# Attention layers of a four-layer graph network on one core: two sets of fourth-layer keys, fourth-layer queries loaded by halves, the last batch's queries in the tile ring, adjacency tiles of the second layer streamed, other due times

## The chip, the cores and the metric

The kernel runs on one core of one Trainium2 chip. The metric is the device time of one execution in microseconds (us), as the median of several executions.

## The reference, cut to what matters

For eight batches of 1024 nodes with 128 features, four layers follow each other, each with a residual and a layer normalisation. All use one 1024 x 1024 adjacency.

```python
x = _layernorm(x + L0(x, adj, prior=adj))   # 8 heads, leaky_relu(src + dst) + beta * log(adj + eps), masked softmax over nodes
x = _layernorm(x + L1(x, adj))              # 1 head, leaky_relu(src + dst), masked softmax
x = _layernorm(x + L2(x, adj))              # 4 heads, q k v, scores clipped to +-10, softmax within chunks of 128 nodes
x = _layernorm(x + L3(x, adj))              # 4 heads, q k v, masked softmax over all 1024 nodes
```

The fourth layer (L3) is the one that the title speaks of; the code calls it layer 3, and the third it calls layer 2:

```python
q = (x @ wq.T + bq).reshape(b, n, H, HD).transpose(0, 2, 1, 3)
k = (x @ wk.T + bk).reshape(b, n, H, HD).transpose(0, 2, 1, 3)
v = (x @ wv.T + bv).reshape(b, n, H, HD).transpose(0, 2, 1, 3)
scores = jnp.einsum('bhnd,bhmd->bhnm', q, k) / jnp.sqrt(jnp.float32(HD))
scores = jnp.where(adj[None, None] == 0, -jnp.inf, scores)
attn = jax.nn.softmax(scores, axis=-1)
```

## The kernel before, in words

**A planner writes every engine's order.** The work is cut into named stages: `stages` gives each a due time (`Times`, with the constants at the head of the file) and the stages it needs, and `in_turn` lets each engine take, of what is ready, the stage with the smallest due time. It holds back nothing until its due time, so due times only rank the stages. The result is a fixed order for each of PE, DVE, ACT, POOL and SP. SP issues nearly all DMAs, one after the other, and a DMA that waits for a semaphore holds back those behind it. A batch b has due times shifted by `SLOT` from those of batch b - 1, so several batches are under way at once, each in another layer.

**The first two layers.** `mul` (L1162, DVE) builds one tile of 128 source nodes x 1024 nodes for one head in `ring`, which has 8 tiles; 64 of them make a batch. `gmm` (L1431, PE) sums four of them against the values. In the second layer `l1` (L1327, DVE, two instructions) multiplies by `present`, the 0/1 adjacency, eight tiles of which stay in memory for all batches; `l1mm` (L1486, PE) sums the tile. `ring` is used by these two layers alone.

**The last two layers.** Queries and keys are projected on PE (`q`, `k`, L1494), split into a high and a low half-precision part (`hi` on ACT, `lo` on DVE L1334), stored in DRAM (`part`, SP L857, buffer `parts_d`) and loaded back stacked on 96 partitions (`stack`, SP L871, three DMAs each into `qs` and `ks`). A unit of either layer is 128 keys x 512 queries x 4 heads, 16 units to a batch: `sc` (L1524 scores and L1525, which adds the mask; PE), `ex` (L1067, the exponential on ACT, into one of two `pair` buffers) and `av` (L1550, PE). The third layer also clips on POOL (L905), sums each chunk (`den`, L1532), takes the reciprocal on ACT through `den_log` (`rc`, L1078 and L1080) and multiplies on DVE (`mu`, L1380). The units of all batches form one fixed sequence: third layer of b + 2, fourth layer of b + 1, third layer of b + 3, and so on.

**The maxima.** Before its units, the fourth layer of a batch runs 32 stages `mx` (L1508, two matmuls of 128 queries x 512 keys each), each followed by `mxr` on DVE (L1352, mask and row maximum) and `mxe` on ACT (L1043, exponential and its sum). When all are through, `mln` (L1050, ACT), `mto` (L1359, DVE), `mt` (L1514, PE), `mrw` (L1038, ACT), `mrl` (L1364, DVE) and `mrd` (L880, two small DMAs into two more rows of `qs`) hand the row constants to the units. The mask rows come through two buffers (`absrow`, L829).

**What holds the maxima back.** There is one `qs` and one `ks` for the fourth layer. `stack` waits for the last score matmul of the fourth layer of the batch before, in the planner and in SP's code:

```python
if b:
    for h in range(4):
        sp.wait_ge(*filled(("sc", l, b - 1, 2 * NT - 1, h)))
```

and the first `mx` waits for both: `pe.wait_ge(s_stack[3], 96 * (b + 1))`.

## Time and profile before

| what | value |
|---|---|
| median of 3 runs | 2026.35 us (2018.26 to 2029.87) |
| the profiled execution, time / span | 2021.18 us / 2019.4 us |
| mean granted TensorE clock | 0.942 |
| PE busy, matmuls | 1725.2 us (85%) |
| DVE busy | 1632.0 us (81%) |
| ACT busy | 1169.6 us (58%) |
| POOL busy | 544.6 us (27%) |
| DMA, mean | 105 GB/s |

Times in the rows below are microseconds from the start of the span. A busy PE is not PE at its peak, since matmuls overlap in its pipeline; a clock of 1.00 is 2.4 GHz, and 0.50 is 1.2 GHz. What bounds a stretch is read from that stretch, not from the shares of the whole span.

### The profile page before, as it was taken

The numbers are of one execution on the slowest core, as the hardware profiler recorded it, in microseconds if no ns is written. First come the engines' busy times: TensorE is split into PE (matmuls) and PEld (weight loads), VectorE is DVE, ScalarE is ACT, GpSimd is POOL, SyncE is SP. The second block draws the span as 40 slices with busy tenths as digits, with TensorE's granted clock in tenths as the row PEclk, the third lists the DMA queues.
The fourth block names the chain that finished last, engine by engine and source line by source line (L and its number), as shares of the span: only waits on it lengthen the run. The fifth ranks groups of instructions, "written<-read, shape, count | busy, mean of one in ns | idle before, by whom it ended". The sixth has DMA issues, their size and how long they took to land. (4 is left out here: it accounts for less than half of the span.)

```text
span 2019.4 us, 30551 instructions
## 1 busy us (share of the span) xinstructions
PE 1725.2 (85%) x10360; PEld 668.7 (33%) x10360; DVE 1632.0 (81%) x2819; ACT 1169.6 (58%) x2115; POOL 544.6 (27%) x405
## 2 busy tenths in 40 slices
PE   4566779868989889998999889999989899989877
PEld 1124225323423334333433333333433343322312
DVE  7998898999999789978999799978997776265361
ACT  5011234426655666557665766557665777698685
POOL 0000234413340244204340245104340343154000
PEclk9777889989999999999999999999999999999959
DMA  8242631452254322642155313542152303210210
GB/s 306 87 148 74 187 116 63 147 171 86 68 157 150 92 60 92 183 147 69 58 157 168 86 57 104 174 137 70 47 166 97 89 16 95 74 48 17 63 52 11
DMA packets 142649, 211.43 MB, mean 105 GB/s; under 512 B 9824, under 2 KB 86112, under 8 KB 142496
## 3 DMA queue, kind: packets, MB, share of 16 engines
q1 hardware_dynamic: 141344, 205.29, 33.7%
q10 hardware_dynamic: 1152, 4.19, 0.5%
q8 instruction: 84, 1.38, 0.3%
q14 instruction: 69, 0.57, 0.1%
HBM read 169.22 MB, written 40.11 MB: 104 GB/s over the span
## 5 line engine op out<-in xcount | busy, mean ns | idle before, releaser
L1067 ACT ACTIVATE pair<-psX 128x512 f32<-128x512 f32 x1024 | 546.7, 600 | 249.5 <-PE psX L1525 249.0
L1162 DVE SCALAR_TENSOR_TENSOR ring<-rho,cj,edges 128x1024 f32<-128x1024 f32 x448 | 602.4, 1391 | 16.3 <-PE psX L1431 7.5
L905 POOL TENSOR_SCALAR pair<-pair 128x1024 f32<-128x1024 f32 x256 | 315.5, 1239 | 732.8 <-ACT pair L1067 732.4
L1524 PE MATMUL psX<-qs,ks 96*128 96x512 f16 (+1 forms) x1024 | 396.6, 387 | 36.1 <-ACT pair L1067 9.5
L1525 PE MATMUL psX<-absent,identb 128*128 128x512 fp8e4 x1024 | 393.5, 384 | 0.0
L1352 DVE CUSTOM_DVE_ANT_0 psX<-psX,absrow 128x1024 f32<-128x1024 f32 x256 | 309.5, 1235 | 58.4 <-PE psX L1508 58.4
L1431 PE MATMUL psX<-ring,vp 128*32 128x512 f32 x2048 | 285.4, 679 | 73.2 <-DVE ring L1162 69.9
L1043 ACT ACTIVATE psX<-psX,mcol 128x1024 f32<-128x1024 f32 x256 | 278.4, 1088 | 102.4 <-DVE mcol L1352 101.5
L1550 PE MATMUL psX<-pair,vals 128*32 128x512 f32 x2048 | 275.0, 608 | 2.4 <-ACT pair L1067 1.6
L1524 PEld LDWEIGHTS psX<-qs,ks 96*128 96x128 f16 (+1 forms) x1024 | 100.2, 98 | 394.4 <-issue 175.1
L915 POOL TENSOR_TENSOR U<-U,chunk 128x512 f32<-128x512 f32 x112 | 166.2, 1484 | 211.6 <-DVE chunk L1380 210.3
L1508 PE MATMUL psX<-ks,qs 96*128 96x512 f16 x512 | 166.0, 419 | 51.0 <-DMA ks<-parts_d 21.5
L1532 PE MATMUL psX<-pair,ones 128*32 128x512 f32 x1024 | 142.7, 631 | 28.1 <-POOL pair L905 22.2
L922 POOL TENSOR_TENSOR xb<-xb,bo 128x1024 f32<-128x1024 f32 x16 | 43.7, 2732 | 424.7 <-DMA xb<-xs_d 424.7
L1078 ACT ACTIVATE den_log<-psX,consts 128x512 f32<-128x512 f32 x128 | 88.4, 691 | 105.6 <-PE psX L1532 105.4
L1431 PEld LDWEIGHTS psX<-ring,vp 128*32 128x32 f32 x2048 | 58.8, 118 | 243.9 <-issue 119.5
L1486 PE MATMUL psX<-U,ring 128*128 128x129 f32 x1024 | 126.6, 278 | 10.7 <-ACT psX L1043 6.5
L1486 PEld LDWEIGHTS psX<-U,ring 128*128 128x128 f32 x1024 | 124.3, 194 | 24.6 <-issue 9.5
L1525 PEld LDWEIGHTS psX<-absent,identb 128*128 128x128 bf16 x1024 | 101.2, 99 | 72.1 <-issue 9.4
L1327 DVE SCALAR_TENSOR_TENSOR ring<-rho,cj,present 128x512 f32<-128x512 f32 x128 | 108.7, 899 | 1.3 <-PE psX L1486 1.3
L1508 PEld LDWEIGHTS psX<-ks,qs 96*128 96x128 f16 x512 | 38.6, 100 | 180.4 <-ACT psX L1043 86.0
L1380 DVE TENSOR_TENSOR chunk<-psX,rden 128x512 f32<-128x512 f32 x112 | 76.0, 682 | 22.1 <-PE psX L1550 16.1
(143 smaller groups left out, 1578.8 us busy)
## 6 DMA issues: line engine op xcount, KB each, us to landing
edges<-edge_d SPq DMA_DIRECT2D x112, 512.0 KB, 3.4
rho<-rows_d SPq DMA_DIRECT2D x64, 512.0 KB, 4.8
absrow<-absent_d SPq DMA_DIRECT2D x64, 256.0 KB, 2.6
xb<-xs_d SPq DMA_DIRECT2D x32, 512.0 KB, 4.1
parts_d<-hilo SPq DMA_DIRECT2D x32, 512.0 KB, 3.1
xs_d<-xb SPq DMA_DIRECT2D x24, 512.0 KB, 3.2
qs<-parts_d SPq DMA_DIRECT2D x48, 256.0 KB, 4.8
ks<-parts_d SPq DMA_DIRECT2D x48, 256.0 KB, 5.9
```

What stands on the lines that cost most here:

```text
L905: nc.gpsimd.tensor_scalar(tile, tile, math.exp(CLIP), math.exp(-CLIP), ALU.min, ALU.max).then_inc(s_clip, 1)
L915: nc.gpsimd.tensor_tensor(part, part, chunk[:, i % 2, :], ALU.add).then_inc(s_ad, 1)
L1043: nc.scalar.activation(slot(use), slot(use), ACT.Exp, bias=mcol[:, col:col + 1], scale=-1.0, accum_out=mden[:, col:col + 1]).then_inc(free ...
L1067: nc.scalar.activation(pair[:, 2 * (m % 2) + h // 2, (h % 2) * HALF:(h % 2 + 1) * HALF], slot(use), ACT.Exp)\
L1162: nc.vector.scalar_tensor_tensor(g_buf(stage), rho_buf(("rho", b, h)), cj[:, b % 2, jt, h:h + 1], edge, ALU.max, ALU.mult).then_inc(s_mul, 1)
L1352: nc.vector.tensor_tensor_reduce(slot(use), slot(use), absrow[:, a % 2, :], -1.0, HIGHEST_MIN, ALU.add, ALU.min, mcol[:, h * NT + it:h * N ...
L1431: ins = mm(o[q * 32:(q + 1) * 32, i * HALF:(i + 1) * HALF], vp32[g][:, 17 * (4 * jt + q):17 * (4 * jt + q) + 32], g_buf(("mul", b, g, jt, ...
L1486: ins = mm(o[:, i * 2 * P:i * 2 * P + P + 1], tile[:, a * HALF + i * P:a * HALF + (i + 1) * P], vals1[:, j + a, :], start=(j + a == 0 and ...
L1508: ins = mm(o[:, c * HALF:(c + 1) * HALF], qs[3][0:ROWS, h, it * P:(it + 1) * P], ks[3][0:ROWS, h, c * HALF:(c + 1) * HALF], start=True, st ...
L1524: mm(o, ks[l][0:n_rows, h, jt * P:(jt + 1) * P], qs[l][0:n_rows, h, cols], start=True, stop=False)
L1525: mm(o, identb[:, :], absent[:, jt, cols], start=False, stop=True).then_inc(s_xw, 1)
L1550: ins = mm(o[h * 32:(h + 1) * 32, :], vals[l][:, jt, h * HD:(h + 1) * HD], pair[:, 2 * m + h // 2, (h % 2) * HALF:(h % 2 + 1) * HALF], sta ...
```

## The change

1. **Keys of two batches.** A second buffer `ks3b` is added, and batch b of the fourth layer uses one of the two by turns (`operand`). Its keys need the last scores of batch b - 2 only.
2. **Queries by halves.** `stack` of the fourth layer's queries loads columns 0 to 511, and the new stage `stack2` columns 512 to 1023, three DMAs each. The first half needs the first eight units of the batch before, the second all sixteen. The first sixteen `mx` need the first half.
3. **Last queries in the ring.** The last batch's fourth-layer queries, with the two rows of constants, go into the first two tiles of `ring` once the last `gmm` and `l1mm` are through. They wait for no fourth-layer unit of batch 6. Its maxima and units are due `LAST_AHEAD` = 94.93 earlier.
4. **Adjacency tiles streamed.** `present` shrinks from eight tiles to two. The tiles are stored once to DRAM (`prst`), and each `l1` gets its piece, two tiles x 512 columns, by a DMA (`prl`) that waits for the `l1` two before it. That is 64 loads and 8 stores more on SP.
5. **No `den_log`.** The logarithm is written into `rden` and the exponential taken there in place.
6. **Other due times.** `ONE_AT` (the second layer's start) 217.0 to 230.97, `TILE_STEP` 2.63 to 2.88, `L1_STEP` 2.86 to 2.59, `THREE_STEP` 7.84 to 8.36.

```diff
--- before.py
+++ after.py
...
-ONE_AT = 217.0
+ONE_AT = 230.97
...
-TILE_STEP = 2.63
-L1_STEP = 2.86
+TILE_STEP = 2.88
+L1_STEP = 2.59
 TWO_STEP = 6.11
-THREE_STEP = 7.84
+THREE_STEP = 8.36
+LAST_AHEAD = 94.93
...
-        self.maxima = b * SLOT + MAXIMA_AT
-        self.three = b * SLOT + THREE_AT
+        self.maxima = b * SLOT + MAXIMA_AT - ahead
+        self.three = b * SLOT + THREE_AT - ahead
...
+    def operands_free(layer, b, units):
+        return [("sc", layer, b - 1, units - 1, h) for h in range(4) if b > 0]
+
+    def queries_free(b, units):
+        if b == seq.in_ring:
+            return [("gmm", b, 1, NT - 1), ("l1mm", b, 7)]
+        return operands_free(3, b, units)
 
...
+            if layer == 2:
+                step(t1 + 3.0, ("stack", 2, b, i), ("part", 2, b, i), *operands_free(2, b, 2 * NT))
+            elif i:
+                step(t1 + 3.0, ("stack", 3, b, 1), ("part", 3, b, 1), *operands_free(3, b - 1, 2 * NT))
+            else:
+                step(t1 + 3.0, ("stack", 3, b, 0), ("part", 3, b, 0), *queries_free(b, NT))
+                step(t1 + 30.0, ("stack2", 3, b), ("part", 3, b, 0), *queries_free(b, 2 * NT))
...
             use(t + 0.5 * h, ("sc", layer, b, i, h), ("ex", layer, b, i, h), ("stack", layer, b, 0), ("stack", layer, b, 1),
+                when(layer == 3, "stack2", 3, b),
...
         for u in range(8):
             t, half = at.tile1(u), u // 4
-            step(t, ("l1", b, u), ("pres", NT - 1), ("rho1", b), ("wg1", b, 0), ("wg1", b, 1), seq.tile_freed_by(("l1", b, u)),
+            step(t - 6.0, ("prl", b, u), ("l1", b, u - 2) if u >= 2 else ("l1", b - 1, u + 6) if b else ("prst", NT - 1),
+                 when(not b and u < 2, "prst", NT - 2))
+            step(t, ("l1", b, u), ("prl", b, u), ("rho1", b), ("wg1", b, 0), ("wg1", b, 1), seq.tile_freed_by(("l1", b, u)),
...
                 use(t, ("mx", b, it, h), ("mxe", b, it, h), ("stack", 3, b, 0), ("stack", 3, b, 1),
+                    when(it >= NT // 2, "stack2", 3, b),
...
-        step(t0 + 92.0, ("mrd", b), ("mrl", b), *(("sc", 3, b - 1, 2 * NT - 1, h) for h in range(4) if b))
+        step(t0 + 92.0, ("mrd", b), ("mrl", b), *queries_free(b, 2 * NT))
...
         step(20.0 + 9.0 * it, ("eds", it), ("edm", it))
-        step(100.0 + 10.0 * it, ("pres", it), ("abs8", it))
+        step(60.0 + 7.0 * it, ("pres", it), ("abs8", it), when(it >= 2, "prst", it - 2))
+        step(61.0 + 7.0 * it, ("prst", it), ("pres", it))
...
         ks = {l: sb(f"ks{l}", [P, 4, N], F16) for l in (2, 3)}
+        ks3 = [ks[3], sb("ks3b", [P, 4, N], F16)]
...
+        def operand(m, l, b):
+
+
+            if l == 3 and m:
+                return ks3[b % 2]
+            if l == 3 and b == seq.in_ring:
+                return ring[:, 0:2, :].rearrange("p a n -> p (a n)").bitcast(F16).rearrange("p (h n) -> p h n", h=4)
+            return (qs, ks)[m][l]
+
         def slot(stage):
...
+                elif name == "prl":
+                    b, u = key
+                    half, j, k = u // 4, 2 * (u % 4), 8 * b + u
+                    if k < 2:
+                        for i in range(2):
+                            sp.wait_ge(s_prst[i], 16 * (NT // 2))
+                    else:
+                        sp.wait_ge(s_l1, k - 1)
+                    sp.dma_start(present[:, u % 2, :].rearrange("p (j n) -> p j n", j=2),
+                                 present_d[j:j + 2, :, half * HALF:(half + 1) * HALF].rearrange("j p n -> p j n")).then_inc(s_prl[u % 2], 16)
...
+                elif name in ("stack", "stack2"):
+                    l, b, m = (*key, 0)[:3]
+                    units, cols, done = 2 * NT, slice(0, N), s_stack
+                    if l == 3 and m:
+                        done = s_k3
+                    elif l == 3:
+                        half = 1 if name == "stack2" else 0
+                        units, cols, done = NT * (half + 1), slice(half * HALF, (half + 1) * HALF), s_q3[half]
+                    last_user = b - 2 if l == 3 and m else b - 1
+                    if l == 3 and not m and b == seq.in_ring:
+                        sp.wait_ge(s_gmm, len(sums_use))
+                    elif last_user >= 0:
                         for h in range(4):
-                            sp.wait_ge(*filled(("sc", l, b - 1, 2 * NT - 1, h)))
-                    else:
+                            sp.wait_ge(*filled(("sc", l, last_user, units - 1, h)))
+                    if b == 0:
                         sp.wait_ge(s_mul, nth["mul", 0, 1, NT - 1, 3])
                         for t in FIRST_IN[l, m]:
                             sp.wait_ge(s_adjT[t], 32)
                     sp.wait_ge(s_part[m], 16 * parts[l, b])
-                    dst = (qs, ks)[m][l]
+                    dst = operand(m, l, b)
                     for r, part in enumerate(((0, 0, 1), (0, 1, 0))[m]):
-                        sp.dma_start(dst[r * HD:(r + 1) * HD, :, :],
-                                     parts_d[l - 2, m, part, :, :, :].rearrange("h d n -> d h n")).then_inc(s_stack[l], 16)
+                        sp.dma_start(dst[r * HD:(r + 1) * HD, :, cols],
...
                     act.wait_ge(s_abs8, t + 1)
-                    nc.scalar.activation(present[:, t, :], absent[:, t, :], ACT.Identity, bias=ones[:, 0:1], saturate=False)\
+                    if t >= 2:
+                        act.wait_ge(s_prst[t % 2], 16 * (t // 2))
+                    nc.scalar.activation(present[:, t % 2, :], absent[:, t, :], ACT.Identity, bias=ones[:, 0:1], saturate=False)\
                         .then_inc(s_pres, 1)
...
                     use = ("den", b, i)
                     act.wait_ge(s_den, nth[use])
-                    nc.scalar.activation(den_log[:, :], slot(use), ACT.Ln, bias=consts[:, 1:2]).then_inc(free_sem(use), 1)
+                    nc.scalar.activation(rden[:, k % 2, :], slot(use), ACT.Ln, bias=consts[:, 1:2]).then_inc(free_sem(use), 1)
                     act.wait_ge(*freed(use))
-                    nc.scalar.activation(rden[:, k % 2, :], den_log[:, :], ACT.Exp, scale=-1.0).then_inc(s_rden, 1)
...
                         dve.wait_ge(s_wg1, 2 * b + 2)
-                        dve.wait_ge(s_pres, NT)
+                    dve.wait_ge(s_prl[u % 2], 16 * (4 * b + u // 2 + 1))
                     dve.wait_ge(s_gmm, sums_use[seq.tile_freed_by(stage)])
                     for i in range(2):
                         ins = nc.vector.scalar_tensor_tensor(tile[:, i * HALF:(i + 1) * HALF], rho_buf(("rho1", b))[:, cols],
-                                                             cj1[:, j + i:j + i + 1], present[:, j + i, cols], ALU.max, ALU.mult)
+                                                             cj1[:, j + i:j + i + 1], present[:, u % 2, i * HALF:(i + 1) * HALF], ALU.max, ALU.mult)
                     ins.then_inc(s_l1, 1)
                 elif name == "lo":
...
                     b, it, h = key
                     if it == 0:
-                        pe.wait_ge(s_stack[3], 96 * (b + 1))
+                        pe.wait_ge(s_k3, 48 * (b + 1))
+                    if it in (0, NT // 2):
+                        pe.wait_ge(s_q3[2 * it // NT], 48 * (b + 1))
                     for c in range(2):
-                        ins = mm(o[:, c * HALF:(c + 1) * HALF], qs[3][0:ROWS, h, it * P:(it + 1) * P],
-                                 ks[3][0:ROWS, h, c * HALF:(c + 1) * HALF], start=True, stop=True)
+                        ins = mm(o[:, c * HALF:(c + 1) * HALF], operand(0, 3, b)[0:ROWS, h, it * P:(it + 1) * P],
+                                 operand(1, 3, b)[0:ROWS, h, c * HALF:(c + 1) * HALF], start=True, stop=True)
                     ins.then_inc(s_xw, 1)
                 elif name == "mt":
                     b, = key
```

**The order on PE around the last maxima.** Before, on PE, the 64 matmuls of the last batch's 32 maxima (L1508) stand behind the last unit of batch 6, its values (L1501) and its output projection (L1563); L1524 and L1525 ahead of them are scores of batch 6, those behind are of batch 7:

```order
L1524 MATMUL psX<-qs,ks 128x512
L1525 MATMUL psX<-absent,identb 128x512
L1550 MATMUL psX<-pair,vals 32x512 x4
L1501 MATMUL psX<-wv,xT 128x128 x8
L1563 MATMUL psX<-wo,U 128x128 x8
L1508 MATMUL psX<-ks,qs 128x512 x64
L1514 MATMUL psX<-identf,mtot 32x128
L1524 MATMUL psX<-qs,ks 128x512
```

The values' projection and the output projection fill none of the maxima's time there. After the change, at the same place on PE, the maxima are L1569 and read `ks3b` and `ring`, scores are L1589 and L1590, `av` is L1615 and `mt` is L1575:

```order
L1589 MATMUL psX<-qs,ks 128x512
L1590 MATMUL psX<-absent,identb 128x512
L1569 MATMUL psX<-ks3b,ring 128x512 x4
L1615 MATMUL psX<-pair,vals 32x512 x4
L1569 MATMUL psX<-ks3b,ring 128x512 x2
L1589 MATMUL psX<-qs,ks 128x512
L1590 MATMUL psX<-absent,identb 128x512
L1569 MATMUL psX<-ks3b,ring 128x512 x54
L1589 MATMUL psX<-qs,ks 128x512
L1590 MATMUL psX<-absent,identb 128x512
L1589 MATMUL psX<-qs,ks 128x512
L1590 MATMUL psX<-absent,identb 128x512
```

Fifty-four of batch 6's 64 score pairs stand ahead of the first maximum, three more among the maxima, and seven behind the last one, six of these ahead of `mt` and one behind it.

**The order on SP there.** SP's last piece had two stores of parts, three loads of `qs` and three of `ks`. After the change it reads (L906 stores the parts, L929 stacks, L878 loads mask rows, L938 is `mrd`):

```order
L906 DMA parts_d<-hilo 128x2x1024 x2
L929 DMA ring<-parts_d 32x4x512 x6
L929 DMA ks3b<-parts_d 32x4x1024 x3
L878 DMA absrow<-absent_d 128x1024 x6
L938 DMA ring<-mrow 1x32x128 x2
```

Nine DMAs instead of six stand between the parts and the last batch's first maximum, keys last.

**The order on PE where batch 4's maxima begin.** After the change, on PE, L1569 is a maximum of batch 4, L1589 on `qs` and `ks` are scores of batch 5's third layer, and L1589 on `qs` and `ks3b` are scores of batch 3's fourth:

```order
L1569 MATMUL psX<-ks,qs 128x512 x2
L1589 MATMUL psX<-qs,ks 128x512
L1590 MATMUL psX<-absent,identb 128x512
L1589 MATMUL psX<-qs,ks 128x512
L1590 MATMUL psX<-absent,identb 128x512
L1615 MATMUL psX<-pair,vals 32x512 x4
L1589 MATMUL psX<-qs,ks 128x512
L1590 MATMUL psX<-absent,identb 128x512
L1589 MATMUL psX<-qs,ks 128x512
L1590 MATMUL psX<-absent,identb 128x512
L1569 MATMUL psX<-ks,qs 128x512 x2
L1589 MATMUL psX<-qs,ks3b 128x512
```

Before, the first maximum stood behind the last unit of batch 3, its values and an output projection; now four score pairs of batch 3 are still to come.

**The order on DVE around the second layer.** After the change, batch 3's `l1` (L1386) stand on DVE among maxima of batch 1 (L1411, a pair of rows each) and `mu` (L1439):

```order
L1386 SCALAR_TENSOR_TENSOR ring<-rho,cj,present 128x512 x2
L1411 ISA psX,mcol<-psX,absrow 128x1024
L1411 ISA mcol 128x1
L1386 SCALAR_TENSOR_TENSOR ring<-rho,cj,present 128x512 x2
L1439 TENSOR_TENSOR chunk<-psX,rden 128x512
L1386 SCALAR_TENSOR_TENSOR ring<-rho,cj,present 128x512 x2
L1411 ISA psX,mcol<-psX,absrow 128x1024
L1411 ISA mcol 128x1
L1386 SCALAR_TENSOR_TENSOR ring<-rho,cj,present 128x512 x2
```

Each `l1` needs a piece of `present` whose load may start when the `l1` two before it is through; what lies between these two hides the load.

## Rows read from the trace of the kernel before

**Rows 1.** The page: engines' busy time, granted clock in tenths by 40 slices.

```profile
PE 1725.2 (85%) x10360; PEld 668.7 (33%) x10360; DVE 1632.0 (81%) x2819; ACT 1169.6 (58%) x2115; POOL 544.6 (27%) x405
...
PEclk9777889989999999999999999999999999999959
```

**Rows 2.** Windows, batch by batch: length, busy time (instructions) of engines, clock, DMA.

```profile
654.70:880.50 225.80, 206.53 (x1302) 81.65 (x1301) 200.72 (x347) 142.99 (x262) 67.98 (x49) 0.98 0.38 112
...
1105.70:1330.80 225.10, 206.34 (x1300) 81.73 (x1297) 200.54 (x346) 142.84 (x261) 67.96 (x49) 0.98 0.37 113
```

**Rows 3.** Windows, columns PE, PEld, DVE, ACT, POOL: fourth-layer stretch, then third-layer stretch.

```profile
1046.70:1134.10 87.40, 81.79 (x523) 31.55 (x521) 74.30 (x124) 45.47 (x84) 6.67 (x4) 0.98 0.51 150
1134.10:1272.10 138.00, 124.39 (x775) 50.16 (x776) 126.77 (x225) 97.34 (x180) 61.26 (x45) 0.99 0.28 87
```

**Rows 4.** Windows of the end: batch 6's units, last maxima, last units, last rows.

```profile
1848.80:1904.10 55.30, 54.52 (x301) 18.21 (x298) 15.58 (x60) 39.02 (x74) 1.38 (x2) 0.97 0.10 32
...
1912.00:1953.00 41.00, 32.52 (x64) 4.66 (x64) 39.94 (x72) 36.74 (x63) 2.34 (x1) 0.50 0.23 64
...
1958.50:2006.50 48.00, 47.19 (x256) 13.72 (x256) 0.00 (x0) 33.87 (x65) 0.00 (x0) 0.97 0.00 1
2006.50:2019.40 12.90, 2.02 (x16) 1.86 (x16) 5.64 (x25) 1.11 (x3) 0.00 (x0) 0.75 0.14 41
```

**Rows 5.** PE's waits in the whole span: us in total, times, longest.

```profile
PE psX L1508 <- DMA ks<-parts_d: 21.5, 8, 4.2
```

**Rows 6.** Timeline at batch 4's first maximum: start, us, instruction, idle before it.

```profile
1344.58 1.25 SPq L871 DMA_DIRECT2D ks<-parts_d  x3
...
1347.97 1.95 PE L1563 MATMUL psX<-wo,U 128*128 128x128 f32 x16
1352.62 1.02 PE L1508 MATMUL psX<-ks,qs 96*128 96x512 f16 x4 [2.70 <-DMA ks<-parts_d]
...
1355.79 0.63 PE L1524 MATMUL psX<-qs,ks 96*128 96x512 f16 x1
```

**Rows 7.** Timeline from the last batch's parts to its first maximum.

```profile
1880.23 2.08 SPq L857 DMA_DIRECT2D parts_d<-hilo  x2
...
1893.95 0.38 PE L1524 MATMUL psX<-qs,ks 98*128 98x512 f16 x1
...
1902.39 1.27 SPq L871 DMA_DIRECT2D qs<-parts_d  x3
...
1911.99 4.24 PE L1508 MATMUL psX<-ks,qs 96*128 96x512 f16 x9 [4.16 <-DMA ks<-parts_d]
```

**Rows 8.** Timeline from the last maxima to the first unit behind them.

```profile
1954.25 0.32 ACT L1050 ACTIVATE mlnd<-mden,consts 128x32 f32<-128x32 f32 x1
...
1955.95 1.15 SPq L880 DMA_DIRECT2D qs<-mrow  x2
1958.48 0.11 PEld L1524 LDWEIGHTS psX<-qs,ks 98*128 98x128 f16 x1 [3.47 <-issue]
```

**Rows 9.** Groups by line, 1043.4 to 1268.8: count, busy us, mean ns, idle before.

```profile
L1162 DVE SCALAR_TENSOR_TENSOR ring<-rho,cj,edges 128x1024 f32<-128x1024 f32 x64 | 86.0, 1390 | 0.0
...
L1352 DVE CUSTOM_DVE_ANT_0 psX<-psX,absrow 128x1024 f32<-128x1024 f32 x32 | 38.8, 1230 | 4.9 <-PE psX L1508 4.9
...
L1327 DVE SCALAR_TENSOR_TENSOR ring<-rho,cj,present 128x512 f32<-128x512 f32 x16 | 13.9, 918 | 0.0
...
L1380 DVE TENSOR_TENSOR chunk<-psX,rden 128x512 f32<-128x512 f32 x14 | 9.5, 682 | 1.4 <-PE psX L1550 1.4
...
L1334 DVE SCALAR_TENSOR_TENSOR hilo<-psX,bq,hilo 128x1024 f16<-128x1024 f32 x2 | 2.6, 1278 | 0.1
```

**Rows 10.** DMA issues of the whole span: KB each, median us from issue to landing.

```profile
rho<-rows_d SPq DMA_DIRECT2D x64, 512.0 KB, 4.8
absrow<-absent_d SPq DMA_DIRECT2D x64, 256.0 KB, 2.6
...
parts_d<-hilo SPq DMA_DIRECT2D x32, 512.0 KB, 3.1
```

56 lines of the change are left out of this document (33 added, 23 removed).

## The prediction

> **What bounds the kernel now.** I read the page first. PE is busy 85% of the span and DVE 81% [rows 1], which names no bound, and the granted clock sits at nine tenths except at the start and in the last slices, where it falls to five. So the kernel has to be read by stretch. From 654.7 to 1330.8 it repeats itself: 225.8 us for one batch, 225.1 for the one two later, with PE busy 206 and DVE 200 in each [rows 2]. The windows cut at the third layer's multiplications (`mu`) split that period in two. From the last `mu` of one batch to the first of the next, 87.4 us, in which the fourth layer runs, PE is busy 81.8 and DVE 74.3. From there to the last `mu`, 138.0 us, PE is busy 124.4, DVE 126.8 and ACT 97.3 [rows 3]. In both parts two engines are nearly full and wait for each other only shortly; neither bounds alone. ACT and POOL are behind them.
>
> The end is another case. Batch 6's last units take 55.3 us, then the last batch's maxima run alone for 41.0 us at clock 0.50, then its units for 48.0 and the last rows for 12.9 [rows 4]. The maxima there go at DVE's pace: 39.94 us of the 41.0 are DVE, 36.7 ACT. Ahead of them PE waits 4.16 us for the keys. The chain behind that wait is short: SP issued the parts at 1880.23, but the stacks only at 1902.39, when batch 6's last scores had read `qs` and `ks`, and the first maximum ran at 1911.99 [rows 7]. In the steady part the same wait is smaller: 2.70 us at batch 4, and the score matmul behind it still takes 0.63 us [rows 6]; over the whole span it is 21.5 us in 8 waits [rows 5], 17.3 without the last one.
>
> **The end, step by step.** With the ring and `ks3b`, nothing of batch 6 holds the stacks back.
> - The parts are issued over 1880.23 to 1882.3; the first stored ones can be read some 3.1 us after their issue [rows 10], so the stacks can start at about 1885. From the first query DMA to the first maximum it took 1911.99 - 1902.39 = 9.6 us for six DMAs [rows 7]. There are nine now with the keys last, each issue costs 1.27 / 3 = 0.4 us, so 9.6 + 1.3 = 10.9, and the keys are there at about 1896. PE reaches the first maximum after 54 of 64 score pairs; the 54th began at 1893.95 [rows 7] in the kernel before. So the load is still the later of the two, by some 2 us, and the maxima begin at 1896 in place of 1912: **16 us gained**.
> - The block keeps DVE's pace, 41 us. It holds three score pairs of batch 6, whose exponentials take 0.6 us each on ACT, and loses the normalisation of another batch, which stood inside it: zero to 2 us, I take 0.
> - From `mln` at 1954.25 to the next unit's first weight load at 1958.48 it took 4.2 us [rows 8]. Now three exponentials of batch 6 stand on ACT ahead of `mrw`, which with 1.1 us already waited for beforehand adds about 1 us. The seven remaining score pairs, two `av` and the values' projection fill this wait: hidden. **1 us lost.**
> - The output projection of batch 6, 1.95 us as in [rows 6], stood in idle time and now stands among the last batch's units, where PE is busy 47.19 of 48.0 [rows 4]. **1.9 us lost**, rounded to 1.5 because ACT is 33.9 there.
> - The rest, 48.0 + 12.9, stays.
> Sum of the end: 16 - 1 - 1.5 = 13.5 us, between 9 (the keys 4 us later) and 16.
>
> **The steady part, step by step.** Four periods run at full load. The order moves work from the third-layer part to the fourth-layer part. Counted on DVE between the same two `mu`: 27 tiles become 23, 29 maxima 28, both `lo` and one row maximum leave, one addition comes. By [rows 9] that is 4 x 1.39 + 1.23 + 2 x 1.28 + 1.2 - 1.2 = 9.3 us. On PE, between the matching `av`, a `gmm`, a maximum, two score pairs and the projections of q and k leave, some 6 us (a projection of q and k together costs about 3.5 us by the same view's rates, the `gmm` 1.8). Then the long part has 126.8 - 9.3 = 117.5 of DVE and 118 of PE, and ends 6 to 9 us earlier; I take 130.5 for 138.0. The short part gets PE 81.8 + 6 = 88 and DVE 74.3 + 9.3 = 83.6, and loses the 2.7 us wait and what the low clock behind it cost (0.63 in place of 0.38 a matmul, for some 3 us, so 1.5). By PE it is then about 89 long against 87.4. Sum 219.5 against 225.4: up to 6 us a period. But with both engines over 94% full in the short part, waits between them grow, and no row shows by how much; if the short part grew by all of the 9.3 of DVE the gain would be 138.0 - 130.5 - 9.3 = -1.8, a small loss. I take **3 us a period, 12 for four**, and 2 for the other seams, where the key wait also goes (three of the 17.3 / 7 = 2.5 us waits, a third of it kept). Range -7 to +28.
>
> **The streamed adjacency tiles.** A piece is 128 KB. The nearest row is the mask row of 256 KB, 2.6 us from issue to landing; the far one is `rho`, 4.8 us for 512 KB [rows 10]. Between an `l1` and the one two later stand one `l1` (two of 0.67 to 0.92 us), a maximum of 1.23 and a `mu` of 0.68 [rows 9]: 3.3 to 3.9 us. With 0.4 us of issue and 2.6 of landing the load takes 3.0 and is hidden. Six loads a batch wait so, and SP issues them one behind the other with little between. I take 0.3 us a batch for the tight ones and 2 us for the whole kernel, between 0 and the price below. In the Trainium skill, "DMA: Bandwidth & Descriptors", section Specifications, transfers reach the line rate from 512 bytes on; a row of a piece is just 512 bytes, so by that rule the landing would not suffer and the term would be the same 2 us; no run here has shown such a load yet.
>
> **What costs nothing.** `prst` and `pres` lie in the first 120 us, when ACT is nearly idle; the first `l1` comes at about 174. If they were late, batch 0's second layer would wait, and DVE has tiles of batch 1 to do. Writing the logarithm into `rden` adds no wait, since the buffer's reader was waited for ahead of it anyway; ACT has room in that part (97.3 of 138.0). The extra 24 stack DMAs take 0.4 us each of SP, which mostly waits. The due times move batch 0's second layer a few tiles back, which I take as 0 between -5 and 5.
>
> **Sum.** 13.5 + 14 - 2 = 25.5 us. The profiled execution took 2021.2, so it would take 1995.7; the median of the runs shown is 5.2 higher, 2026.35, and gives 2000.9. I forecast **2001 us**, 1.2% less. A difference of 0.5% (10 us) is about what a measurement of this kernel tells from no change.
>
> **Rivals.**
> - *Only the end gains.* The two engines' waits eat what the periods win: the short part, at 98% of PE and 94% of DVE, is the place. 2026 - 13.5 + 2 = 2015. For it: both sums of the period stay the same. Against it: a wait of 2.7 us with a slow clock behind it goes. Chance 0.22.
> - *The period falls to its work.* The lighter long part follows its DVE work (9 us) and the short one PE alone: 6 to 8 us a period, 5 periods, 35 us more than nothing, with the end 49: 1978. Chance 0.13.
> - *Slower: the present loads come late.* If a load took 4.8 us as `rho` does, and 0.4 of issue, each of the 48 loads that have only 3.3 to 3.9 us would stop DVE for 1.3 to 1.9 us: 62 to 91 us, of which half might be taken up by PE's backlog. 2026 - 27 + 45 = 2044. It decides from 0.75 us a load on (36 us eats the gain and 10 more). For it: they wait in SP's one queue, behind each other. Against it: the 256 KB row. Chance 0.08.
> - *The change does nothing.* The last stacks are issued late for another reason (SP stands at a mask row's wait), the periods lose 2 us each by the coupling: 2020 to 2026. Chance 0.09.
> - *The forecast*, 1990 to 2011: chance 0.48.
>
> By the Trainium skill, "TensorE: Matmul & The Clock Gate", section "Why this matters for your kernels", idle gaps between bursts of matmuls put PE back to half clock. [Rows 4] agree: the lone maxima have clock 0.50 and the units behind 0.97. The last maxima stay nearly alone after the change, so this would remain.
>
> **How the numbers follow.** The median is 2001. The range runs from the good rival's edge, 1980, to 2022, which takes in the end-only case and half of the no-change one; beyond it lie the slow rival and part of the fast one, under 2 in 10. Faster by over 0.5% (below 2016): the forecast, the fast rival and most of the first, 0.76. Within 0.5%: 0.14. Slower: 0.10.
>
> **What would show it.** The first L1569 of the last batch at its stacks' landing, some 16 us earlier relative to batch 6's last unit than before; no wait of L1569 for `ks` elsewhere; the period of 225 at about 222; the L1386 without idle time before them that ends with a landing of `present`. I am wrong if the period does not move or grows, if L1386 waits over 0.5 us each, or if the last maxima still begin behind batch 6's last unit.

## The result, and the profile after

| | median us (lowest to highest) | ratio to before, 95% interval |
|---|---|---|
| before | 2024.26 (2018.26 to 2029.87) | |
| after | 1936.21 (1931.07 to 1938.06) | 0.9556 [0.9534, 0.9579] |

The kernel is 88 us faster, where 25 us were forecast. The profiled execution of the kernel after took 1931.07 us. Its page has these lines, which answer to [rows 1] and, for the last, to the last part of the forecast on the streamed tiles:

```profile
PE 1692.5 (88%) x10360; PEld 673.6 (35%) x10360; DVE 1624.6 (84%) x2819; ACT 1171.0 (61%) x2115; POOL 553.9 (29%) x406
...
PEclk9878789978999999999999999999999999999979
...
present<-present_d SPq DMA_DIRECT2D x64, 128.0 KB, 2.1
```

PE and DVE execute exactly as many instructions as before (10360 and 2819), in less time and with less idle time between them. The second last slice, with clock 5 of 10 before, has 7.

**Where the time came from.** The windows of the kernel after, cut at the same `mu` as [rows 3] (third-layer part, then fourth-layer part, of batches 2, 3 and 4):

```profile
667.60:792.60 125.00, 116.27 (x759) 49.69 (x757) 115.85 (x216) 88.80 (x166) 56.66 (x44) 1.00 0.23 72
792.60:879.30 86.70, 85.22 (x540) 32.63 (x539) 82.02 (x132) 54.03 (x96) 12.26 (x6) 1.00 0.67 201
879.30:1008.20 128.90, 119.01 (x757) 51.47 (x755) 117.88 (x217) 89.19 (x166) 56.86 (x44) 0.97 0.22 68
...
1094.90:1219.00 124.10, 116.20 (x759) 49.66 (x757) 114.95 (x216) 88.79 (x166) 56.50 (x44) 1.00 0.24 72
1219.00:1305.70 86.70, 85.22 (x539) 32.63 (x538) 82.00 (x132) 54.07 (x96) 12.30 (x6) 1.00 0.67 202
```

The long part fell from 138.0 to between 124.1 and 128.9 us; the short one stayed at 86.7 (it was between 85.9 and 87.4), though it now holds 82.0 us of DVE in place of 74.3. Both parts are nearly full, and there is less idle time beside the same work. The same over three whole periods, one row of before and one of after:

```profile
683.70:1358.30 674.60, 620.04 (x3886) 246.05 (x3887) 602.55 (x1038) 429.77 (x786) 203.89 (x147) 0.98 0.38 113
```

```profile
667.60:1305.70 638.10, 607.34 (x3886) 248.92 (x3885) 594.84 (x1039) 428.74 (x783) 206.76 (x147) 0.99 0.41 125
```

PE has 3886 matmuls in both. A period is 224.9 us before and 212.7 after, 12.2 less: 4.2 of it is PE busy for a shorter time (206.7 to 202.5, the third-layer part at a clock of 1.00, 0.97 and 1.00, where before it was 0.99, 0.98 and 0.99) and 8.0 is PE's idle time (18.2 to 10.2). DVE's idle time fell from 24.0 to 14.4.

The last maxima of batch 7 begin 42.0 us after its last third-layer unit, in place of 58.7. From that unit to the end of the span it takes 153.2 in place of 166.1: **the end gives 12.9 us**, where 13.5 were forecast. The windows that answer to [rows 4] are these (the maxima, the units, the last rows):

```profile
1817.80:1857.30 39.50, 32.80 (x80) 5.47 (x79) 37.26 (x61) 37.57 (x64) 0.00 (x0) 0.59 0.15 41
1867.90:1916.10 48.20, 47.41 (x274) 15.19 (x271) 6.88 (x26) 33.93 (x67) 2.36 (x1) 1.00 0.08 23
1916.10:1929.00 12.90, 2.02 (x16) 1.86 (x16) 5.65 (x25) 1.11 (x3) 0.00 (x0) 0.81 0.15 41
```

The rest came ahead of the end: batch 7's last third-layer unit ends at 1775.8 in place of 1853.3, 77.5 us earlier (the two profiled executions differ by 90 us, the medians by 88). Batch 0's first `mu` is 5.6 us earlier; then, from the first `mu` of b to that of b + 1, the period changes by +5.8 (b = 0), -16.3, -12.4, -10.8, -13.4, -12.4 and -11.8 us.

**Who waits less.** DVE's waits between 640 and 1520, about four periods, in the kernel before, and then in the kernel after (what waits, for whom, us in total, times, longest):

```profile
DVE vals L1342 <- PE psX L1501: 17.6, 4, 4.9
DVE psX L1352 <- PE psX L1508: 15.5, 14, 3.1
DVE xb L1185 <- PE psX L1452: 9.0, 4, 2.3
...
DVE dm L1262 <- PE psX L1421: 6.5, 4, 1.6
DVE top L1287 <- PE psX L1465: 5.8, 4, 1.5
...
DVE dm L1302 <- PE psX L1473: 4.9, 4, 1.8
```

```profile
DVE psX L1411 <- PE psX L1569: 19.5, 19, 2.2
...
DVE vals L1401 <- PE psX L1560: 7.5, 5, 1.8
...
DVE dm L1321 <- PE psX L1480: 1.1, 4, 0.3
```

These are some of a dozen small waits that come back once a period. The line numbers of after are some 60 higher for the same work (L1352 is L1411, L1262 is L1321). All DVE waits of that window sum up to 94 us before and 68 after. Some went wholly (the two `top` and the `dm` of L1302, which belong to the start of the second layer), `vals` and the `dm` of L1262 shrank, and others grew (the row maxima, from 15.5 to 19.5 us; waits for the loads of `rho`, none before and 4.6 us after). The largest single change, 2.5 us a period, is `vals`, the eviction of the fourth layer's values. It stands at the seam, where one batch's fourth layer ends and the next one's begins. In the kernel before it waited 4.23 us for the projection, and the maxima had to wait behind it:

```profile
1337.01 6.06 DVE L1162 SCALAR_TENSOR_TENSOR ring<-rho,cj,edges 128x1024 f32<-128x1024 f32 x5
1347.30 1.22 DVE L1342 TENSOR_TENSOR vals<-psX,bv 128x1024 f32<-128x1024 f32 x1 [4.23 <-PE psX L1501]
1349.95 1.23 DVE L1185 TENSOR_TENSOR xb<-psX,xb 128x1024 f32<-128x1024 f32 x1 [1.43 <-PE psX L1563]
1353.25 1.23 DVE L1352 CUSTOM_DVE_ANT_0 psX<-psX,absrow 128x1024 f32<-128x1024 f32 x1 [2.07 <-PE psX L1508]
```

In the kernel after the keys are there before the last units have gone, and four maxima stand in this gap:

```profile
1298.37 1.22 DVE L1411 CUSTOM_DVE_ANT_0 psX<-psX,absrow 128x1024 f32<-128x1024 f32 x1
...
1301.85 1.26 DVE L1411 CUSTOM_DVE_ANT_0 psX<-psX,absrow 128x1024 f32<-128x1024 f32 x1
...
1304.60 1.22 DVE L1401 TENSOR_TENSOR vals<-psX,bv 128x1024 f32<-128x1024 f32 x1 [1.43 <-PE psX L1560]
```

### The profile page after: what moved, and what is told of

It is laid out like the page before. It is cut to its first block, busy times and chain, and to the rows that moved or that the text cites. A ratio compares the mean times of both kernels' runs of the same rounds, so it can differ in the third digit from the quotient of the medians.

```text
span 1929.0 us, 30803 instructions
## 1 busy us (share of the span) xinstructions
PE 1692.5 (88%) x10360; PEld 673.6 (35%) x10360; DVE 1624.6 (84%) x2819; ACT 1171.0 (61%) x2115; POOL 553.9 (29%) x406
## 4 chain that ended last, share of the span: by engine, by line
PE 52%; DVE 12%; issue 7%; ACT 7%; POOL 2%; DMA 0%; DVEq 0%; SPq 0%; ACTq 0%; POOLq 0%
PE psX L1615 9%; PE psX L1589 9%; PE psX L1590 8%; PE psX L1490 6%; DVE ring L1221 4%; PE psX L1597 4%; PE psX L1545 4%; ACT psX L1104 4%; PE psX L1569 3%; DVE psX L1411 2%; PE psX L1553 2%; ACT pair L1128 2%; PE psX L1628 2%; PE psX L1560 1%; POOL U L974 1%
## 5 line engine op out<-in xcount | busy, mean ns | idle before, releaser
L964 POOL TENSOR_SCALAR pair<-pair 128x1024 f32<-128x1024 f32 x256 | 309.3, 1217 | 690.3 <-ACT pair L1128 689.5
L1590 PE MATMUL psX<-absent,identb 128*128 128x512 fp8e4 x1024 | 393.5, 384 | 0.0
L1411 DVE CUSTOM_DVE_ANT_0 psX<-psX,absrow 128x1024 f32<-128x1024 f32 x256 | 310.6, 1231 | 88.4 <-PE psX L1569 88.2
L1490 PE MATMUL psX<-ring,vp 128*32 128x512 f32 x2048 | 278.9, 659 | 58.9 <-DVE ring L1221 54.8
L1589 PE MATMUL psX<-qs,ks 96*128 96x512 f16 (+1 forms) x768 | 298.0, 388 | 24.4 <-ACT psX L1104 11.1
L1615 PE MATMUL psX<-pair,vals 128*32 128x512 f32 x2048 | 277.2, 607 | 3.8 <-ACT pair L1128 2.1
L974 POOL TENSOR_TENSOR U<-U,chunk 128x512 f32<-128x512 f32 x112 | 179.3, 1601 | 163.0 <-DVE chunk L1439 161.5
L1597 PE MATMUL psX<-pair,ones 128*32 128x512 f32 x1024 | 144.1, 620 | 38.4 <-POOL pair L964 19.7
L1589 PEld LDWEIGHTS psX<-qs,ks 96*128 96x128 f16 (+1 forms) x768 | 75.2, 98 | 291.1 <-issue 140.9
L1590 PEld LDWEIGHTS psX<-absent,identb 128*128 128x128 bf16 x1024 | 101.1, 99 | 78.9 <-issue 5.7
L1137 ACT ACTIVATE rden<-psX,consts 128x512 f32<-128x512 f32 x128 | 88.0, 688 | 66.0 <-PE psX L1597 64.6
L1386 DVE SCALAR_TENSOR_TENSOR ring<-rho,cj,present 128x512 f32<-128x512 f32 x128 | 112.6, 923 | 7.0 <-PE psX L1545 3.9
L1439 DVE TENSOR_TENSOR chunk<-psX,rden 128x512 f32<-128x512 f32 x112 | 76.2, 681 | 19.8 <-PE psX L1615 11.0
L1244 DVE TENSOR_TENSOR xb<-psX,xb 128x1024 f32<-128x1024 f32 x24 | 29.3, 1220 | 68.0 <-PE psX L1628 60.2
L1569 PE MATMUL psX<-ks,qs 96*128 96x512 f16 x256 | 75.6, 384 | 9.0 <-ACT psX L1104 6.0
```

Of the source, the lines that this page charges most:

```text
L964: nc.gpsimd.tensor_scalar(tile, tile, math.exp(CLIP), math.exp(-CLIP), ALU.min, ALU.max).then_inc(s_clip, 1)
L974: nc.gpsimd.tensor_tensor(part, part, chunk[:, i % 2, :], ALU.add).then_inc(s_ad, 1)
L1411: nc.vector.tensor_tensor_reduce(slot(use), slot(use), absrow[:, a % 2, :], -1.0, HIGHEST_MIN, ALU.add, ALU.min, mcol[:, h * NT + it:h * N ...
L1490: ins = mm(o[q * 32:(q + 1) * 32, i * HALF:(i + 1) * HALF], vp32[g][:, 17 * (4 * jt + q):17 * (4 * jt + q) + 32], g_buf(("mul", b, g, jt, ...
L1589: mm(o, operand(1, l, b)[0:n_rows, h, jt * P:(jt + 1) * P], operand(0, l, b)[0:n_rows, h, cols], start=True, stop=False)
L1590: mm(o, identb[:, :], absent[:, jt, cols], start=False, stop=True).then_inc(s_xw, 1)
```

## The experiments

The change is two things: buffers (second keys, halves, ring, streamed tiles) with the planner's rules for them, and four due times. Fourteen kernels take them apart. Each is timed against the kernel before on the same chip (its median there was 2021 to 2028 us), so times of different experiments compare to within a few us only; a period is the mean over batches 2 to 4 of the profiled execution, as above.

### Due times and buffers apart

The kernel after with the due times of before:

```diff
-ONE_AT = 230.97
+ONE_AT = 217.0
-TILE_STEP = 2.88
-L1_STEP = 2.59
+TILE_STEP = 2.63
+L1_STEP = 2.86
-THREE_STEP = 8.36
+THREE_STEP = 7.84
```

> The changed kernel with the four old due times (ONE_AT 217.0, TILE_STEP 2.63, L1_STEP 2.86, THREE_STEP 7.84); buffers, streamed tiles and the last batch as changed. Of the 88 us that the change brought, some 13 are from the end of the last batch and some 75 from the periods before. If the buffers make the periods shorter (theory K, keys and queries of two batches let the maxima start inside the fourth layer), nearly all stays: 1936 to 1950 us, a period of 211 to 217 us. If the due times do it (theory D), only the end is left: 2005 to 2015 us and periods of 224 to 226. If each needs the other, between: 1960 to 1995.

Measured: 1978.6 us, ratio 0.9775 [0.9757, 0.9794], a period 217.9. The reverse, the kernel before with these four numbers as after:

> The kernel before with the four new due times alone; one set of keys and queries, resident adjacency tiles. Theory K: within 10 us of the kernel before (2014 to 2034), or slower. Theory D: 1945 to 1960 us, periods of 211 to 217, since only the 13 us of the end are missing. Both needed: 1975 to 2010.

Measured: 1999.25 us, ratio 0.9868 [0.9845, 0.9892], a period 221.6. So on the kernel before the due times alone give 1.3%, 25 us, without any buffer, and on top of the buffers they give 42 us (1978.6 to 1936.2). The term that I had priced at nothing is as large as the rest. Both kernels landed where "each needs the other" was expected.

A good part of it lies where I had looked for it, in the first batches. The first `mu` of batch 2 stands at 683.7 us before and at 692.0 with the old due times on the new buffers, but at 667.2 with the new due times on the kernel before and at 667.6 in the kernel after: 16.5 and 24.4 us, in single profiled executions.

The waits tell the two halves apart. These are DVE's, between 640 and 1520, in the first of the two kernels (new buffers, old due times), then in the second (new due times alone):

```profile
DVE vals L1401 <- PE psX L1560: 8.6, 4, 2.2
...
DVE psX L1411 <- PE psX L1569: 6.4, 12, 1.0
...
DVE top L1346 <- PE psX L1524: 5.8, 4, 1.5
...
DVE top L1349 <- PE psX L1524: 4.5, 4, 1.1
...
DVE dm L1361 <- PE psX L1532: 1.8, 3, 0.6
```

```profile
DVE psX L1352 <- PE psX L1508: 31.6, 12, 4.5
DVE vals L1342 <- PE psX L1501: 20.0, 4, 5.0
```

The three waits at the start of the second layer (`top` twice and `dm`), 15.2 us before, stay with the buffers alone (12.1) and are gone with the new due times, with or without buffers. Those for the fourth layer's values and maxima, 33.1 us before, fall to 15.0 with the buffers alone, rise to 51.6 with the due times alone, and are 27.0 with both. So the due times take one set of waits away and deepen the other, and the buffers shorten that one. For DVE the two add up: its idle time falls by 7.0 us a period with the buffers alone, by 2.7 with the due times alone and by 9.6 with both. PE's falls by 4.1, 1.2 and 8.0, more than the sum, as the times do (46, 25 and 88 us), and the runs do not show why.

### The second keys in the steady part

The kernel after, in which the fourth layer's keys and queries of batches 0 to 6 wait for the last scores of the batch before, as they did (in the planner and in SP's code):

```diff
-        return operands_free(3, b, units)
+        return operands_free(3, b, 2 * NT)
...
-                step(t1 + 3.0, ("stack", 3, b, 1), ("part", 3, b, 1), *operands_free(3, b - 1, 2 * NT))
+                step(t1 + 3.0, ("stack", 3, b, 1), ("part", 3, b, 1), *operands_free(3, b - (b == seq.in_ring), 2 * NT))
...
-                    last_user = b - 2 if l == 3 and m else b - 1
+                    last_user = b - 2 if l == 3 and m and b == seq.in_ring else b - 1
...
-                            sp.wait_ge(*filled(("sc", l, last_user, units - 1, h)))
+                            sp.wait_ge(*filled(("sc", l, last_user, 2 * NT - 1, h)))
```

> The changed kernel, but the fourth layer's keys and queries of batches 0 to 6 wait again for the last scores of the batch before; the last batch is free as in the change, the due times are the new ones. Theory K: periods go back to 222 to 226 us and the time to 2000 to 2015. Theory D: 1936 to 1950. By the wait alone (2.7 us with a slow clock behind it, 4 us a period, six periods) it would be 1960.

Measured: 1971.1 us, ratio 0.9748 [0.9717, 0.9779], a period 219.7. None of the three expected ranges has it; it lies between the wait alone (1960) and Theory K (2000 to 2015). The early keys and queries, with the order that they allow, are worth 35 us, 7.0 a period. Its DVE waits, in the same stretch, have the seam again, 5.0 us a period (4.4 in the kernel before):

```profile
DVE psX L1411 <- PE psX L1569: 22.4, 13, 3.6
DVE vals L1401 <- PE psX L1560: 20.0, 4, 5.0
```

### The end

```diff
-LAST_AHEAD = 94.93
+LAST_AHEAD = 0.0
...
-        self.in_ring = B - 1
+        self.in_ring = -1
```

> The changed kernel with the last batch treated as the others: queries in their own buffer, LAST_AHEAD 0. The prediction's term for the end was 13.5 us, part of which the second key buffer and the halved queries give without the ring (the first half and the keys can be loaded early). All of it lost: 1949 us. If the keys by turns already bring most: 1938 to 1944. If the planner, seeing the last batch's maxima due later, places them wholly behind batch 6: 1950 to 1960.

Measured: 1943.65 us, ratio 0.96 [0.9582, 0.9618]. It lies in the middle range, in which the keys by turns bring most of the end. The ring and the earlier due times of the last batch are worth 7.4 us. Without them the last maxima begin 46.8 us behind the last third-layer unit in place of 42.0, and take 46.9 us in place of 39.5.

### Is DVE's spare time in the short part free?

After these four I believed that DVE's 12 us of idle time in the fourth-layer part (Theory M in the texts) could take work at no cost, and that this was what the due times used. Forty reductions of 1.208 us, 48.3 us together, were put into DVE's order of the kernel before, ahead of tiles of the third-layer part, or of the fourth-layer part (`g == 1`):

```diff
                     h = 4 * g + q
+                    if b >= 3 and g == 0 and 2 <= jt < 6 and q % 2 == 0:
+                        link(nc.vector.tensor_reduce(junk[:, :], gammaB[:, :].unsqueeze(1).broadcast_to([P, NT, P]), AX.X, ALU.add))
```

Their results are read by nothing.

> The kernel before with 40 reductions of 128x1024 more on DVE (about 1.2 us each, 48 us in all, results unused), eight for each of batches 3 to 7 ahead of tiles of the first head group, which lie in the third-layer part (138 us, DVE 127). Theory M (the third-layer part is as long as its DVE work and some 10 to 13 us of waits, the fourth-layer part as long as its PE work): nearly all of it appears, 40 to 50 us, so 2064 to 2075. Theory N (both parts are bound by PE and DVE together, no place is special): the same as for the other placement, 20 to 35 us in each.

Measured: 2098.2 us, ratio 1.0352 [1.0323, 1.038], 1.46 us for each us put in, beyond both expected ranges. The third-layer part of batch 4 in it:

```profile
1184.30:1334.90 150.60, 129.67 (x775) 53.66 (x776) 136.49 (x233) 96.85 (x178) 59.62 (x45) 0.95 0.27 82
```

It is 12.6 us longer than in [rows 3], for 9.7 us of work: the same 775 matmuls keep PE busy 5.3 us longer, at a clock of 0.95 in place of 0.99.

> The same 40 reductions ahead of tiles of the second head group, which lie in the fourth-layer part (87 us, PE 82, DVE 74). Theory M: DVE's idle 13 us take the 10, PE sets the length, 0 to 15 us in all, so 2024 to 2040. Theory N: 20 to 35 us, 2044 to 2060.

Measured: 2074.9 us, ratio 1.0235 [1.021, 1.026], 0.98 us for each, again beyond both ranges. The windows of batch 4 of this kernel (third-layer, fourth-layer part) show that the short part took all of it:

```profile
1164.60:1301.80 137.20, 124.67 (x775) 49.74 (x776) 126.52 (x225) 97.34 (x180) 62.17 (x45) 0.99 0.30 92
1301.80:1399.50 97.70, 85.49 (x523) 32.58 (x523) 83.52 (x131) 46.45 (x85) 6.69 (x4) 0.95 0.45 132
```

The part grew from 86.2 to 97.7 us for 9.7 us of DVE's work, its idle time did not shrink (12.3 and 14.2), and the clock fell from 0.98 to 0.95. **The theory of free spare time fell**: idle time in a fixed order is a sum of waits for particular results, and work put somewhere else does not fill them.

### One due time, and one wait

The kernel after with only `ONE_AT` (where the second layer's chain of a batch begins) as before:

> The changed kernel with ONE_AT alone set back to 217.0. Its order has 30 tiles and both hi/lo splits in the third-layer part, in place of 23 tiles and none. Theory M: DVE's work there goes from 116 back to about 127, the part to some 137 us, the period from 212.7 to about 222, the time to 1985 to 2000. If the gain of the due times is not in this shift but in the other constants: 1936 to 1950.

Measured: 1972.5 us, ratio 0.9729 [0.9698, 0.9761], between the two expected ranges. One number carries 36 of the 42 us, if it is the one that changes; the period is 216.8. The long part grew by 13.5 us and the short one shrank by 9.3: more work moves from one to the other than the net shows.

Now the reverse of it for the buffers: the planner is told the old rules and old due times, and makes the old order of the units and maxima; only the waits at run time know of the second keys and of the halves. The ring is not used, and the tiles are streamed.

```diff
-        return operands_free(3, b, units)
+        return operands_free(3, b, 2 * NT)
...
-                step(t1 + 3.0, ("stack", 3, b, 1), ("part", 3, b, 1), *operands_free(3, b - 1, 2 * NT))
+                step(t1 + 3.0, ("stack", 3, b, 1), ("part", 3, b, 1), *operands_free(3, b, 2 * NT))
...
-                step(t1 + 30.0, ("stack2", 3, b), ("part", 3, b, 0), *queries_free(b, 2 * NT))
+                step(t1 + 3.0, ("stack2", 3, b), ("part", 3, b, 0), *queries_free(b, 2 * NT))
```

(and the due times, `LAST_AHEAD` and `in_ring` as in the first and the fourth experiment)

> Two sets of keys and halved queries in SP's and PE's waits alone: the planner is told the old rules and the old due times, so the maxima stand behind the last unit of the batch before, and the stacks stand in SP's queue where they stood. Adjacency tiles are streamed; the last batch is not ahead. Theory M: only the wait of the first maximum and the slow clock behind it go, at most 4 us a period and 4 at the end: 2000 to 2018 us. If the freed wait itself is what the buffers bring (theory W): as with the old due times and the new planner rules, 1978 to 1990.

Measured: 2007.6 us, ratio 0.9906 [0.9879, 0.9932]. Its three periods:

```profile
690.60:1352.30 661.70, 613.08 (x3887) 245.45 (x3885) 601.25 (x1039) 430.30 (x784) 204.45 (x147) 0.99 0.41 120
```

That is 220.6 us a period, 4.3 less than before. The forecast had worked out 2.7 + 1.5 = 4.2 for the wait for the keys. The trace bears it out in kind: PE's 12.0 us of waits for `ks` between 640 and 1520 are gone. It is not that wait in isolation, since this kernel also streams the tiles and has no `den_log`, and the batches differ: the next two periods change by +1.0 and -3.1, so that the mean over five is 3.0. The seam is not repaired: `vals` still waits 4.23 us there, as in the kernel before.

### Is it the amount of work moved, or the order itself?

The counts on DVE in a period's third- and fourth-layer part go from 27 and 37 tiles (`mul`) to 23 and 41, the two `lo` leave the long part, and four maxima stand ahead of the seam. Three neighbours of the kernel after: the three steps old and `ONE_AT` new; `MAXIMA_AT = 668.0` for 660.59; `ONE_AT = 238.0` for 230.97.

> The kernel after with the three steps of the due times (TILE_STEP, L1_STEP, THREE_STEP) as before and only ONE_AT = 230.97 new. All four old gave 1978.6 us, ONE_AT alone old 1972.5, all new 1936.2, so the three steps are worth 6 us if ONE_AT is at its old value. Theory A (the start of the second layer's tiles decides, by moving four sparse tiles and two parts of the halving out of the third-layer part of DVE's order): the composition per period is that of the kernel after (23 tiles and 28 maxima in the third-layer part), so the time is 1936 to 1950 us and a period 213 to 215 us. Theory B (the steps and the start only work together): 1960 to 1980 us, a period 217 to 218 us.

> The kernel after with MAXIMA_AT = 668.0 instead of 660.59: one masked maximum instead of four stands before the values' eviction at the end of the fourth-layer part. Theory S (the maxima fill DVE's wait for the values' projection at the seam): DVE's wait there goes from 1.4 us back to 3 to 5 us and each of the six periods grows by 2 to 4 us, so 1950 to 1965 us. Theory N (the place of the maxima by itself is nothing, since 42 instead of 41 tiles stand in that part and the sum of DVE's work is the same): the wait comes back but is given back in the third-layer part, 1931 to 1943 us.

> The kernel after with ONE_AT = 238.0 instead of 230.97: three more sparse tiles leave the third-layer part (20 and 44 instead of 23 and 41). Theory A taken further (DVE still has 4.7 us of idle in the fourth-layer part and 9.8 in the third-layer part, and the shift goes on paying): 1920 to 1932 us. Theory F (the fourth-layer part's DVE is full by now, 82.0 of 86.7 us busy, so three tiles of 1.22 us lengthen it by as much as they take from the other, and a later last tile costs the end of the tiles): 1936 to 1950 us.

Measured: 1963.1 us, 0.9695 [0.9666, 0.9723]; 1977.7 us, 0.9776 [0.974, 0.9812]; 1992.8 us, 0.9851 [0.982, 0.9882]. The first came out as Theory B had it; the other two are outside every range that was expected of them. All three are worse than the kernel after, by 27, 41 and 57 us. Against the kernel with all four due times old (1978.6) the first gains 16 us by `ONE_AT` alone, where the step the other way had cost 36: what one constant is worth depends on the other three. The first has the same counts of tiles, maxima and `lo` in both parts and loses 3.6 us a period all the same; the last moves three more tiles as Theory A wanted, and loses 9.7 a period. The second was to test the seam. Its wait came back as expected, 3.23 us with one maximum ahead of it:

```profile
1336.84 1.23 DVE L1411 CUSTOM_DVE_ANT_0 psX<-psX,absrow 128x1024 f32<-128x1024 f32 x1 [0.47 <-PE psX L1569]
...
1341.36 1.22 DVE L1401 TENSOR_TENSOR vals<-psX,bv 128x1024 f32<-128x1024 f32 x1 [3.23 <-PE psX L1560]
```

but the seam is 1.8 of the 8.4 us that a period lost. The larger part are waits elsewhere, which the new order made (PE between 640 and 1520):

```profile
PE psX L1597 <- ACT rho L1072: 18.6, 4, 5.0
PE psX L1569 <- ACT psX L1104: 10.2, 12, 1.8
PE psX L1589 <- DVE U L1372: 8.9, 4, 2.2
```

In the kernel after the first of these is 2.8 us in 4 waits. Here `den` (L1597) of the third layer waits 4.65 us a period behind ACT's `rho1` of the second layer. It reads nothing of it; in the code a stage of PE also waits for the bank of `psX` that it is given, and the order gave it one that `rho1` still read.

Last, `ONE_AT` alone on the kernel before, 213.0, 221.0 and 230.97 for 217.0:

> The kernel before with ONE_AT = 213.0 instead of 217.0: 25 and 39 instead of 27 and 37 tiles in the third- and fourth-layer part of DVE's order of a period. Theory A (what counts is how much of DVE's work stands in which part): a little faster, 2005 to 2020 us. Theory D (each value is another order with other short waits, and the values of before are no better than a draw): anything from 2000 to 2080 us, with no relation to the tiles moved; as the kernel before was itself fitted, more likely slower, 2030 to 2070 us.

> The kernel before with ONE_AT = 221.0 instead of 217.0: 24 and 40 tiles, nearly those of the kernel after, with the maxima still behind. Theory A: as the four new due times gave on this kernel, 1995 to 2015 us. Theory D: 2000 to 2080 us without relation to that, more likely slower, 2030 to 2070 us.

> The kernel before with ONE_AT = 230.97, the new value, and the three steps as before: 28 and 36 tiles, so the same as before or one more in the long part, and both lo parts moved. Theory A: 2015 to 2035 us, since no tile leaves the long part. Theory D: 2000 to 2080 us. All four new gave 1999 us; if this gives 1999 us or less the start alone does it.

Measured: 2045.7 us, 1.0104 [1.0073, 1.0135]; 2066.9 us, 1.0195 [1.0157, 1.0234]; 2039.1 us, 1.0091 [1.0058, 1.0124]. All three are slower than before, the middle one most, though its counts in batches 3 and 4 (24 and 40 tiles; 30 and 34 in batch 2) are nearly those of the kernel after. Theory A fell, and there is no trend. Theory D holds, but its range of 80 us could hardly have been missed. The three periods of the middle one:

```profile
692.40:1396.20 703.80, 636.21 (x3886) 248.67 (x3885) 601.69 (x1022) 427.81 (x783) 205.85 (x146) 0.96 0.37 109
```

The same 3886 matmuls and within 1 us the DVE time of before (601.69 against 602.55) take 29 us longer, and PE is busy 16 us longer at a clock of 0.96.

### The runs in one table

| kernel | us | period | PE busy, idle | DVE busy, idle |
|---|---|---|---|---|
| before | 2024.3 | 224.9 | 206.7, 18.2 | 200.9, 24.0 |
| before, `ONE_AT` 213 | 2045.7 | 229.7 | 206.0, 23.8 | 203.8, 25.9 |
| before, `ONE_AT` 221 | 2066.9 | 234.6 | 212.1, 22.5 | 200.6, 34.0 |
| before, `ONE_AT` 231 | 2039.1 | 229.9 | 206.2, 23.7 | 204.2, 25.6 |
| before, more on DVE, third-layer part | 2098.2 | 237.9 | 212.5, 25.4 | 210.0, 27.9 |
| before, more on DVE, fourth-layer part | 2074.9 | 233.3 | 208.1, 25.1 | 209.5, 23.8 |
| before, all four new | 1999.3 | 221.6 | 204.6, 17.0 | 200.3, 21.3 |
| old order, new waits | 2007.6 | 220.6 | 204.4, 16.2 | 200.4, 20.1 |
| after, old due times | 1978.6 | 217.9 | 203.8, 14.1 | 200.9, 17.0 |
| after, last batch not ahead | 1943.7 | 212.1 | 201.7, 10.4 | 198.3, 13.8 |
| after, keys late | 1971.1 | 219.7 | 203.5, 16.2 | 200.8, 18.9 |
| after, `ONE_AT` old | 1972.5 | 216.8 | 202.9, 14.0 | 198.9, 17.9 |
| after, only `ONE_AT` new | 1963.1 | 216.3 | 203.2, 13.1 | 196.8, 19.5 |
| after, maxima later | 1977.7 | 221.1 | 203.8, 17.3 | 199.4, 21.7 |
| after, `ONE_AT` 238 | 1992.8 | 222.4 | 205.9, 16.4 | 195.6, 26.7 |
| after | 1936.2 | 212.7 | 202.5, 10.2 | 198.3, 14.4 |

Leaving out the two kernels with work added, DVE's busy time lies between 195.6 and 204.2 us and PE's between 201.7 and 212.1; DVE's idle time goes from 13.8 to 34.0 and makes most of the difference between periods.

## Why the prediction was wrong

The direction was right, the forecast of 2001 us (1980 to 2022) was not: it is 1936. Point by point:

- **The end, 13.5 us: 12.9, but two terms were off and cancelled.** The start was right: the parts of the last batch are issued at 1802.77, the stacks from 1805.62, and the first maximum ran at 1817.8, 15.0 us behind the parts, where 15.8 were forecast. It is 42.0 us behind the last third-layer unit in place of 58.7, so 16.7 us earlier, where 16 were forecast. The load was not the later of the two, though: the last of the keys landed at 1815.3, and PE came to the maximum 2.5 us later, without a wait for them. From the first maximum to the last batch's first unit it now takes 50.1 us in place of 46.5: 3.6 us lost, where 1 was forecast. About 1 us of it is the later `mrd`, as forecast (2.5 us behind `mln` in place of 1.7). The rest is what the forecast called hidden: two `av` that waited for their exponentials, and then the values' projection (2.05 us), ran on PE until the unit began at 1867.9, although `mrd` had landed at 1865.2. Against that, the output projection of batch 6, priced at 1.5, cost 0.2: the last units take 48.2 us in place of 48.0. That the sum came out within a microsecond is in part luck.
- **The wait for the keys in the steady part, 2.7 + 1.5 us: right in kind and about right in size.** With the old order it gives 4.3 us a period over batches 2 to 4 and 3.0 over batches 2 to 6; that the first agrees to a tenth is luck. In the kernel after, no L1569 waits for a load, as forecast.
- **The steady part, "I take 3 us a period": the step that failed.** It measured 12.2 us a period over batches 2 to 4, and 16.3, 12.4 and 11.8 in batches 1, 5 and 6. The work moved as I had counted it (117.5 us of DVE forecast in the long part, 115 to 118 measured; 83.6 in the short one, 82.0 measured), and the long part fell as forecast or more (130.5 forecast, 124 to 129 measured). But then I let "waits between them grow", halved the 6 us, and gave them to four periods, with 2 us for all the others, 14 in all; the six periods of batches 1 to 6 fell by 77 together. The waits shrank: in the short part, where DVE went from 74.3 to 82.0 us of work, its idle time fell from 13.1 to 4.7. The rival "the period falls to its work" (6 to 8 us a period, 1978, chance 0.13) named the direction and was too small as well; and it took the waits as what stays when the work goes, while the waits were what went.
- **"The due times ... I take as 0 between -5 and 5": the other failed step.** They are worth 25 us on the kernel before and 42 on top of the buffers, of which 16.5 and 24.4 us are won by the first `mu` of batch 2 and the rest in the periods behind it. Their bounds were drawn from the work they move (a few tiles of batch 0), but four numbers that only rank the stages make another order on every engine, and any other order has other waits. On the kernel before, steps of 4 to 14 us in one of them cost 15 to 43 us.
- **The streamed tiles, 2 us: no wait.** A load in rows of 512 bytes landed in 2.1 us, where 2.6 was forecast from the 256 KB row. Of the 128 instructions of L1386 none waited for it, in the kernel after; the only idle time ahead of them is behind PE (6.9 us in 6 waits). In other orders DVE does wait for them a little: 2.1 us in 4 waits with the old due times, 4.3 us in 4 waits with the old order. The slow rival (chance 0.08) has nothing for it. No run has the tiles in memory and all else as after, so a cost by another way is not excluded.

So the gain stands in this ladder, each rung by its ratio: the new waits alone, with streamed tiles, 19 us (0.9906); the planner's rules for them, the ring and the earlier last batch, 27 more (0.9775), of which the ring and the last batch are some 7; the due times, 44 more (0.9556), or 42 by the medians. The rungs do not add up in another order: the due times without the buffers give 25 to 27. What is shown is that the new waits in the old order and the end gave about what was worked out for them, and that the rest came with the order: in the periods, 8.0 of the 12.2 us are idle time of PE, and 4.2 are PE busy for a shorter time with the same matmuls. What is not shown is which of the dozen waits cause the others: one displaced maximum, tested by itself, explained 1.8 of 8.4 us. Why the four values of after fit its buffers so well could not be told from counts of moved work. If they had been searched for with these buffers, and those of before without them, any step away would be likely to lose, and no run here tests this. Of the kernel after, the four neighbours tried are 1.4% to 2.9% slower; the three values of `ONE_AT` tried beside the kernel before are slower by 0.9% to 2.0%, although all four constants together are 1.3% faster there, so that kernel was no low point of the whole ground.

**The clock.** Over three periods the granted clock is 0.98 before and 0.99 after. That 1% is about half of the fall in PE's busy time, 2%. In the worst order (`ONE_AT` 221 on the kernel before) it was 0.96, and 0.93 in the third-layer part of batch 4, and PE was busy 212.1 us a period for the same matmuls, where it is 202.5 in the kernel after. By the Trainium skill, "TensorE: Matmul & The Clock Gate", section "Why this matters for your kernels", idle gaps between bursts bring the array back to half clock; the rows agree in part: the order with the most idle time on DVE (34.0 us a period) has 0.96, but `ONE_AT` 213 on the kernel before, with more idle time on PE (23.8), has 0.99, and 206.0 us of busy PE, about as before. So the sum of the idle time does not set the clock, and the runs do not show what does. The forecast used that rule for the end alone, where the last maxima went from 0.50 to 0.59 with sixteen more matmuls among them.

## What to carry to other kernels

In a kernel whose engines run a fixed order, with two of them about 90% busy or more, the idle time is made of short waits that recur every period, and a change of order may remove or add several us of them a period without touching any work: price edits of due times or priorities with the spread of their neighbours (here 1 to 3% of the time), not with the work they move. When a buffer takes a wait away, the wait itself (4.3 us a period here) is only the first part; the stages that are now free to move can fill gaps elsewhere, and the due times are worth fitting again, for which the old values are no guide here. Idle time of an engine is no room by itself: work put there in a fixed order cost 0.98 us for each us, and 1.46 in the fuller part.

## What was not expected of the hardware

A load of 128 KB in rows of 512 bytes, issued on SP's one queue, landed in 2.1 us (median of 64), less than the 2.6 us of 256 KB. Reductions of 1.208 us put on DVE cost 1.46 times their own duration in the third-layer part. The granted clock there fell from 0.99 to 0.95 with them, and PE was busy 5.3 us longer with the same 775 matmuls: work on DVE can cost time on PE too, beyond the wait for it.
